# The attention loop of a fused attention and expert kernel: three-iteration loop, or 21 iterations written out

### What is the reference?

```python
x = x + attention(layernorm(x), ctx, ctx)      # x, ctx: 32 x 128 x 512, float32
x = x + ffn(layernorm(x), w_router, w_fc, w_proj)

def attention(q, k, v):                        # 8 heads of 16 rows of the 128
    qk = einsum('bdm,bdn->bmn', qh, kh) * scale    # 512 x 512 a head
    return einsum('bmn,bcn->bcm', softmax(qk), vh)

def ffn(x, w_router, w_fc, w_proj):            # 2 experts, hidden 2048
    probs = softmax(x_flat @ w_router.T); top = argmax(probs)
    h = einsum('nd,ehd->enh', x_flat, w_fc)
    a = square(where(h >= 0, h, 0.5 * h))
    out = einsum('enh,edh->end', a, w_proj)    # only expert `top` counts, times its probability
```

### Which lines change?

Iterations 5 to 25 are emitted one by one, as the others already are, instead of from a loop body of three. Every `it` and `b` is then a Python integer, so each wait and each address of the phase is a constant. `settled`, an increment of a semaphore that nobody reads, placed ahead of an operation behind a wait, is no longer called in this phase; it stays in the second phase.

```diff
-        def iterations(eng, emit):
-
-            first = RING + 2
-            end = first + (NB - 4 - first) // RING * RING
-            for it in range(-3, first):
-                emit(it, it % RING)
-            with eng.Fori(first, end, RING) as n:
-                for k in range(RING):
-                    emit(n + k, (first + k) % RING)
-            for it in range(end, NB + 1):
+        def iterations(emit):
+
+            for it in range(-3, NB + 1):
                 emit(it, it % RING)
...
                 if has(b):
                     dve.wait_ge(stats1_done, b + 1)
                     wait(dve, bias1_done, b)
-                    settled(dve)
                     nc.vector.bn_aggr(mv1[:, :], stats1[:, :]).then_inc(mv1_done, 1)
...
-            iterations(dve, step)
+            iterations(step)
```

More of the change, by code:

```diff
@@ L316, in load_x @@
                 wait(sp, q_done, b)
-                settled(sp)
                 sp.dma_start(x_in[:, :], x_eh[b]).then_inc(x_loaded, 16)
@@ L408, in store_weights @@
                     sp.dma_start(wst[w][:, :], block_of(it + 1)).then_inc(wst_loaded[w], 16)
-            iterations(sp, step)
+            iterations(step)
             def load_down(p, e):
@@ L503, in power @@
                 pool.wait_ge(have, b + 1)
-                settled(pool)
                 pool.tensor_scalar(tmp[:, :], var, EPS, None, ALU.add).then_inc(mid, 1)
@@ L590, in step @@
                         in_=row[:, last, :], in_offset=None).then_inc(scattered, 16)
-            iterations(pool, step)
+            iterations(step)
             pool.wait_ge(pad_done, 1)
@@ L687, in o_evac @@
                 nc.scalar.activation(o_sb[:, g, :], o_bank[:, :], ACT.Copy).then_inc(o_moved[g], 1)
-            iterations(sc, step)
+            iterations(step)
             nc.scalar.activation(left_mark[:, :], neghalf[:, :], ACT.Copy).then_inc(scalar_left, 1)
@@ L844, in step @@
                     more_for_vector(it, r, s)
-            iterations(pe, step)
+            iterations(step)
             pe.wait_ge(scalar_left, 1)
```

### What does the profiler show before the change?

The page is one execution under the profiler, slowest core; times in us unless marked ns, Lnnn a source line. Parts: engine busy times, 40 slices in busy tenths (PEclk is TensorE's granted clock), DMA queues, the critical chain, the costliest instruction groups (busy, mean ns, idle before and its releaser), DMA issues.

```text
span 1808.9 us, 35067 instructions
## 1 busy us (share of the span) xinstructions
PE 1645.1 (91%) x8920; PEld 1011.4 (56%) x8921; DVE 1110.8 (61%) x2276; ACT 990.8 (55%) x1906; POOL 406.9 (22%) x751
## 2 busy tenths in 40 slices
PE   4999989898989898999848999999998999999997
PEld 2333334333333333433316888888887888888885
DVE  6899978797979797999613343434443444334332
ACT  1788868686878686888743333333333333333332
POOL 3254434343434343443320000000000000000000
PEclk9999999898989999999978999999999999999999
DMA  3454553444535354455447111111116412212121
GB/s 135 137 174 146 173 167 124 160 146 144 180 121 171 116 185 126 161 187 181 148 160 302 48 45 37 47 35 47 38 44 239 164 53 70 66 50 70 52 70 35
DMA packets 153236, 214.83 MB, mean 119 GB/s; under 512 B 10496, under 2 KB 80128, under 8 KB 150592
## 3 DMA queue, kind: packets, MB, share of 16 engines
q1 hardware_dynamic: 147872, 196.78, 34.0%
q0 software_dynamic: 5280, 17.11, 2.4%
HBM read 102.11 MB, written 59.57 MB: 89 GB/s over the span
## 4 chain that ended last, share of the span: by engine, by line
PE 83%; ACT 6%; issue 6%; DVE 3%; DMA 1%; POOL 0%; SPq 0%; ACTq 0%; DVEq 0%; POOLq 0%
PE v_bank L879 21%; PE o_bank L928 20%; PE o_bank L786 13%; PE a_bank L772 13%; PE a_bank L746 6%; PE v_bank L759 4%; PE v_bank L746 3%; DVE maxes L978 2%; ACT probs L620 2%; ACT o_sb L687 2%; PE v_bank L823 1%; ACT qparts L663 1%; DMA x_res<-in_x 1%; PE v_bank L828 0%; DVE stats L984 0%
## 5 line engine op out<-in xcount | busy, mean ns | idle before, releaser
L978 DVE TENSOR_REDUCE maxes<-v_bank 128x1 f32<-128x512 f32 x1024 | 648.9, 680 | 92.5 <-PE v_bank L759 65.9
L620 ACT ACTIVATE probs<-a_bank 128x512 f32<-128x512 f32 x1024 | 550.6, 607 | 177.4 <-PE a_bank L772 174.4
L759 PE MATMUL v_bank<-kst,qst 64*128 64x512 f32 x1024 | 419.1, 486 | 37.9 <-DVE maxes L978 19.4
L928 PE MATMUL o_bank<-down_sb,act_t 128*128 x1584 | 412.0, 402 | 2.1 <-issue 2.1
L772 PE MATMUL a_bank<-qst,kst 64*128 64x512 f32 x1024 | 404.5, 467 | 9.6 <-ACT probs L620 9.4
L879 PE MATMUL v_bank<-up_sb,f_lnt 128*128 x1584 | 402.1, 403 | 4.0 <-issue 2.1
L772 PEld LDWEIGHTS a_bank<-qst,kst 64*128 64x128 f32 x1024 | 171.9, 188 | 313.6 <-ACT probs L620 228.7
L879 PEld LDWEIGHTS v_bank<-up_sb,f_lnt 128*128 128x128 f32 x1584 | 294.2, 190 | 74.7 <-issue 9.2
L786 PE MATMUL o_bank<-probs,vt 128*32 128x512 f32 x2048 | 280.1, 619 | 47.6 <-ACT o_sb L687 46.9
L928 PEld LDWEIGHTS o_bank<-down_sb,act_t 128*128 128x128 f32 x1584 | 288.1, 188 | 62.8 <-issue 3.0
L1111 DVE TENSOR_TENSOR leaky<-v_bank,half_h 128x512 f32<-128x512 f32 x132 | 91.4, 692 | 253.4 <-ACT half_h L720 253.4
(11 more groups left out here) (94 smaller groups left out, 1220.8 us busy)
## 6 DMA issues: line engine op xcount, KB each, us to landing
kst<-kparts SPq DMA_DIRECT2D x96, 256.0 KB, 4.2
qst<-qparts SPq DMA_DIRECT2D x96, 256.0 KB
rows_in<-sorted_rows SPq DMA_DIRECT2D x66, 258.0 KB, 2.8
up_t<-w_parts SPq DMA_DIRECT2D x32, 512.0 KB, 3.5
down_t<-w_parts SPq DMA_DIRECT2D x32, 512.0 KB
down_sb<-down_t SPq DMA_DIRECT2D x8, 2048.0 KB, 12.9
partial<-y_out SPq DMA_DIRECT2D x33, 256.0 KB, 2.9
part_in<-partial SPq DMA_DIRECT2D x33, 256.0 KB, 3.3
```

The costliest lines, as they stand in the source:

```text
L620: nc.scalar.activation(probs[:, q % 4, j, :], a_slot(it, s, j)[0][:, :], ACT.Exp, scale=SCALE).then_inc(a_read, 1)
L759: nc.tensor.matmul(bank[:, :], qst[top:top + HALF, slot, hp, c * P:(c + 1) * P], kst[top:top + HALF, slot, hp, :], start=True, stop=True). ...
L928: last = nc.tensor.matmul(y_bank[:, :], act_t[:, a, k, :], down_sb[:, place, w, k, :], start=(k == 0 and (a, w) == PRODUCTS[0]), stop=(k = ...
L978: nc.vector.reduce_max(maxes[:, score_slot(r, s), n:n + 1], v_slot(it, s, j)[0][:, :], AX.X).then_inc(v_read, 1)
```

### How fast was the old version?

| | before |
|---|---|
| median of 3 executions | 1810.39 us (1808.01 to 1811.67) |
| profiled execution, its own time | 1810.63 us |
| its span | 1808.9 us |
| TensorE busy | 1645.1 us (91%) |
| VectorE busy | 1110.8 us (61%) |
| ScalarE busy | 990.8 us (55%) |
| GpSimd busy | 406.9 us (22%) |
| mean granted TensorE clock | 0.972 |
| instructions executed | 35067 |

### What did the forecast say?

The prediction took VectorE, nearly always busy, to be a pacing engine of the attention phase, with TensorE waiting mostly for score banks. Jumps 53 us plus registers 1 us: 1810.4 - 54 = 1756 us, between 1750 and 1766.

### Did it help?

Faster: a run takes 3.1% less time than it did.

| | before | after |
|---|---|---|
| median | 1811.03 us (4 executions) | 1754.05 us (4 executions) |
| profiled execution, its own time | 1810.63 us | 1754.39 us |
| its span | 1808.9 us | 1752.7 us |
| VectorE busy | 1110.8 us | 1108.5 us |
| mean granted TensorE clock | 0.972 | 0.987 |

The ratio after to before is 0.9686, 95% interval 0.967 to 0.9703: 57.0 us less. The attention phase ends 941.1 - 884.3 = 56.8 us earlier, so all of it lies there. VectorE's busy time hardly moved.

What follows compares the result with a forecast made beforehand.

Steps and rivals of the forecast that it cites:

- Each jump costs 8.9 us, six cost 53 us: Attention-phase loop: a lap with one jump takes 85.83 us against 3 x 25.65, so 8.9 us each, 53 us for six.
- The gaps are instructions arriving late: VectorE after each jump back: idle 4.06 and 3.05 us with nothing visible to wait for, read as late instructions.
- VectorE's idle time is on the path: Attention phase: VectorE is a pacing engine, so its idle time after the six jumps should lie on the path.
- Taking registers out of the waits gives 1 us: Other attention iterations: constants in waits give at most 0.2 us each, 3 us in all, counted as 1 us.
- The dropped increments give nothing: Dropped semaphore increments on SyncE, GpSimd and beside two short VectorE operations: given no gain.
- straight code starving once an iteration: Straight attention code: 15 more gaps of 8.9 us would give 1944 us; no chance of its own, slower 0.02.

### Why was the prediction right in direction and size, and where a step was off?

The main cause: in the kernel before, VectorE's loop body lay so that its code had to be fetched again after each of six jumps back, with VectorE, which paces this phase, idle twice each time. Written out, the code comes in order and is there in time. The proof is that 16 idle instructions (increments of a semaphore that nobody reads) ahead of VectorE's loop, moving it in its program, took the otherwise untouched kernel from 1809.48 to 1758.62 us, within 4.6 us of the written-out one, with six jumps as before. With the loop moved by 256 instructions (begun three iterations later, and 106 such increments ahead of it) the gaps were back, at 1806.42 us against 1758.67 us without the 106.

- **Each jump costs 8.9 us, six cost 53 us.** Right in size. With the loop on VectorE alone the phase ended at 937.9 us in place of 884.3, 53.6 / 6 = 8.9 us a jump. Single jumps differ: by the iteration marks of the kernel before they cost 7.9 to 9.3 us each, 52.3 in all. The two idle entries of a jump sum to 4.06 + 3.05 = 7.1 us; the rest is TensorE and VectorE getting back into step, as VectorE waited 1.09, 0.50 and 0.37 us for scores behind the jump at 521 us, where another iteration has one such wait of 0.59 us.
- **The gaps are instructions arriving late.** Right: a lap of the kernel before has five instruction packets, two of them inside the gaps, and a lap after the move by 16 has none. But the prediction took the price to belong to a jump, and that is wrong beyond this kernel: with the loop begun three iterations later five jumps cost nothing (1758.67 us). The sum held because the change removed all the jumps, whichever way they were priced.
- **It is a matter of position.** The body is 268 instructions, and the gap stood ahead of the ninth. Moved by 16 instructions (1758.62 us) or by 150 (1758.67 us), the jumps are free; moved by 256, they are paid again (1806.42 us, 8.8 of it an idle stretch near the start, where that kernel has its 106 increments). That is the pattern of code held in blocks of 256 of which two are at hand: a border within the body's first 12 instructions puts a second one ahead of its last few, the body touches three blocks, and the jump goes back to one that was given up. In any other place it touches two. That moving by a whole 256 brings the gaps back is shown; the size of a block and the number kept are inferred, and the runs alone leave them open: 268 is 4 x 64 + 12, so smaller blocks of 128 or 64, with more of them kept, would fit the three moves as well. The Trainium skill, under "Runtime: NRT & Kernel Launch", section "Instruction fetch mechanics", has the instruction memory of most engines hold 512 instructions, refilled in blocks of 16 KiB or 256 instructions, and says: "A taken branch whose target isn't in the current 2-page window forces a DMA fetch of the target page". The traces agree: where the gaps stand, a jump costs 7.0 to 9.3 us, and where the body would touch two such blocks, nothing.
- **VectorE's idle time is on the path.** Right: with the loop on VectorE alone the kernel took 1808.70 us. Of the other engines' jumps the prediction said nothing; with VectorE straight and the others in the loop it took 1758.42 us, so those were free.
- **Taking registers out of the waits gives 1 us.** Too small, the one mis-sized term. Iterations in the loop without a jump took 25.65 us against 25.46, and 21 x 0.19 = 4.0 us; the kernel with VectorE straight measured 4.4 us over the kernel after, the one moved by 16 4.6 us. The prediction called 0.2 us the most for an iteration, applied it to the 15 without a jump and then counted a third of that. But the price of a jump had been taken over iterations with registers, so all 21 had the 0.19 us left to give, and all of it came. 53.3 + 4.0 = 57.3 us, and 57.0 were measured; the 3 us missing from this term cover the 2 us between the 1756 forecast and the 1754 measured. It is not VectorE's: with registers on VectorE alone an iteration took 25.44 us. Which of the other four engines it is, no run tells.
- **The dropped increments give nothing.** Right as far as shown: the straight iterations of the kernel before had them and took 25.46 us, as all do after.
- **The rival, straight code starving once an iteration (1944 us).** It did not happen: all 21 new iterations took 25.46 us. The same section of the Trainium skill says that crossing a block in order is mostly hidden; the trace agrees, with no gap in any of these 21.

### What carries over to other kernels?

An idle entry by "issue" at a fixed place just behind a jump back, on an engine that paces the stage, is worth its length plus the time to get back into step, times the jumps; check in the queues whether instruction packets move inside it. Before writing a loop out, try moving its body by a few instructions or making it shorter: here 16 idle instructions gave 51 us, where writing out gave 57 and made VectorE's program for this phase nearly twice as long. Which engine's loop matters is found by looping one engine alone, as each has its own program.

### What did the runs show of the hardware that was not expected?

- A jump back that finds its code at hand showed no cost: six in 1758.62 us and five in 1758.67 us, both with 25.65 us for every iteration.
- A jump back can make TensorE wait as well. With two laps of nine iterations its body is 1860 instructions, and it stood idle for 7.96 us at the one jump; in a body of 624 it never did. Whether the length or the place of the body decides was not tested, and the longer bodies of VectorE and ScalarE jumped at the same time. That kernel is 13.0 us over the kernel after: 7.9 us in the iteration with the jump, 1.7 us in the one behind it and 18 x 0.19 = 3.4 us.
- 106 bare semaphore increments on VectorE left it idle for 8.81 us near the start of the phase, 83 ns for each. That is an average and not the price of one: 16 of them at the same place moved the next iteration mark by 0.09 us only (35.64 against 35.55 us).
